# A recommender on one core: the score of each history row by three DVE operations a group, or one a slot

**Trace summary.** How to read it: one execution, slowest core, us unless ns; L and a number is a source line. 1 busy time by engine, 2 the same in 40 slices (tenths; PEclk the granted TensorE clock), 3 DMA queues, 4 the chain that set the end, 5 groups by cost and what they waited for, 6 DMA issues and landing times.

```text
span 966.2 us, 13806 instructions
## 1 busy us (share of the span) xinstructions
PE 612.2 (63%) x3161; PEld 487.2 (50%) x3161; DVE 500.0 (52%) x1327; ACT 349.2 (36%) x879; POOL 486.5 (50%) x580
## 2 busy tenths in 40 slices
PE   4344646457364646464646473574848289999998
PEld 3333334336243535353525262453636079888888
DVE  7463644434362636363635353543534527988648
ACT  3021232324041414141423241322314248787547
POOL 7537464644555554646536463736464534290026
PEclk8776676767676777676767785767768579999999
DMA  7112111111111111111111110111111110000000
GB/s 224 41 27 51 33 49 27 50 33 33 44 36 41 34 43 32 47 33 45 36 31 44 33 41 25 50 28 44 29 44 31 42 23 1 1 1 1 1 1 1
DMA packets 17229, 34.51 MB, mean 36 GB/s; under 512 B 8104, under 2 KB 8400, under 8 KB 17168
## 3 DMA queue, kind: packets, MB, share of 16 engines
q0 software_dynamic: 14208, 29.13, 12.2%
q1 hardware_dynamic: 2960, 4.67, 1.5%
HBM read 33.76 MB, written 0.01 MB: 35 GB/s over the span
## 4 chain that ended last, share of the span: by engine, by line
PE 46%; issue 25%; ACTq 8%; ACT 8%; another core or an unknown queue 7%; DVE 4%; DVEq 1%; POOL 0%; POOLq 0%
PE ps L1586 10%; PE ps L1510 8%; ACTq L1234 5%; PE ps L1481 5%; PE ps L1421 4%; ACT scaled L1234 4%; PE ps L1437 3%; PE ps L1523 3%; PE ps L1543 3%; PE ps L1490 2%; ACTq L1273 2%; ACT end_rows L1250 1%; PE ps L1601 1%; PE ps L1400 1%
## 5 line engine op out<-in xcount | busy, mean ns | idle before, releaser
L521 POOL DMA_INDIRECT rows<-in_L_rec_user_table_dram,slot_idx x432 | 407.5, 943 | 354.0 <-issue 140.7
L1234 ACT ACTIVATE scaled<-rows,work (+1 forms) x408 | 136.4, 402 | 229.9 <-issue 214.1
L1510 PE MATMUL ps<-scaled,ident 128*128 (+1 forms) x204 | 139.9, 786 | 102.7 <-ACT scaled L1234 62.9
L1481 PE MATMUL ps<-both_T,w 128*128 128x128 f32 x512 | 98.7, 336 | 140.0 <-issue 140.0
L1481 PEld LDWEIGHTS ps<-both_T,w 128*128 128x128 f32 x512 | 90.9, 250 | 161.7 <-issue 161.6
L835 DVE TENSOR_TENSOR prod<-rows,ps 128x512 f32<-128x512 f32 x122 | 83.3, 683 | 154.1 <-issue 79.0
L712 DVE SCALAR_TENSOR_TENSOR h<-ps,col_no 128x1024 f32<-128x1024 f32 (+1 forms) x34 | 39.2, 1160 | 161.0 <-ACT ranked L1197 111.9
L1510 PEld LDWEIGHTS ps<-scaled,ident 128*128 128x128 f32 x204 | 43.3, 246 | 150.0 <-issue 128.4
L1586 PE MATMUL ps<-h,w 128*128 128x256 f32 (+1 forms) x576 | 113.1, 356 | 0.0
L1586 PEld LDWEIGHTS ps<-h,w 128*128 128x128 f32 x576 | 99.5, 190 | 11.6
L841 DVE TENSOR_REDUCE work<-prod 128x512 f32 (+1 forms) x122 | 83.7, 686 | 15.0 <-issue 5.8
(11 more groups left out here) (230 smaller groups left out, 941.2 us busy)
## 6 DMA issues: line engine op xcount, KB each, us to landing
rows<-in_L_rec_user_table_dram,slot_idx POOLq DMA_INDIRECT x432
w<-in_L_rec_W_dram SPq DMA_DIRECT2D x1, 2048.0 KB
w<-in_L_rec_W_dram SPq DMA_DIRECT2D x1, 1536.0 KB
h<-in_r_history_users_dram SPq DMA_DIRECT2D x2, 400.0 KB, 3.4
wide<-in_L_rec_user_table_dram,own_idx POOLq DMA_INDIRECT x5
wide<-in_L_rec_item_table_dram,own_idx POOLq DMA_INDIRECT x5
last_row<-in_L_rec_user_table_dram SPq DMA_DIRECT2D x1, 64.0 KB
last_item<-in_L_rec_item_table_dram SPq DMA_DIRECT2D x1, 64.0 KB
```

The costliest lines, as they stand in the source:

```text
L521: nc.gpsimd.indirect_dma_start(rows[:, s, :], None, user_table, bass.IndirectOffsetOnAxis(slot_idx[:, s:s + 1], 0)).then_inc(landed[s], 16)
L1234: sc = nc.scalar.activation(to, rows_flat[:, bass.ds(at + j * D, D)], ACT.Copy, scale=score[:, bass.ds(pair + j, 1)])
L1481: nc.tensor.matmul(l1_ps[:, m, :], w1[:, k, m * P:(m + 1) * P], both_T[:, of:of + P], start=(k == 0 and m == blocks.start), stop=False, sk ...
L1510: mm = nc.tensor.matmul(ps[:, 1, :], ident[:, :], scaled[:, bass.ds(at, GROUP * D)], start=first, stop=False, skip_group_check=True)
```

**Starting point.**

| what | before |
|---|---|
| median of 3 runs | 970.48 us (967.05 to 981.17) |
| profiled execution | 968.01 us, span 966.2 us |
| busy, share of the span: TensorE | 612.2 us, 63% |
| DVE | 500.0 us, 52% |
| ScalarE | 349.2 us, 36% |
| GpSimd | 486.5 us, 50% |
| 432 gathers on GpSimd | 407.5 us, 943 ns each |
| last slot scored, at | 792.59 us into the span |
| layer 1's shift made, from | 800.96 us into the span |

**Reference program.**

```
items_emb = item_table[items]                     # 2048 x 128
user_emb = user_table[users]                      # 2048 x 128
hist_emb = user_table[history_users]              # 2048 x 100 x 128
scores = einsum('bhd,bd->bh', hist_emb, user_emb)
user_his_emb = einsum('bh,bhd->bd', scores, hist_emb)
x = concatenate([items_emb, user_his_emb, user_emb], axis=1)
x = dice(batchnorm(x @ W1 + b1, g1, be1), a1)     # 384 -> 1024
x = dice(batchnorm(x @ W2 + b2, g2, be2), a2)     # 1024 -> 512
return x @ W3 + b3
```

**Modification.** A group's score was made by a product of 128 x 512 numbers, a sum, and a comparison joined with a product. Now one small operation makes the four flags of a group, and each slot has one operation of its own that multiplies row, flag and user and writes the sum, after a wait for that slot alone. The last, shorter group of the last tile gets its flags early, its scores have a tile of their own, and its scaled rows go to another buffer. Layer 1's products of the last tile lie in four PSUM banks, two blocks in each, and are handed on per bank. The statistics of the first 14 tiles are written in as one more record, so that one aggregation gives mean and variance; the table load for the reciprocal root stands earlier on ScalarE; 10 filler calls stand behind the last product, not 20.

```diff
 def weigh(g, t, op, bound, feed=False, round_no=None):
-    hold(dve, arrived, g * GROUP + GROUP)
     at = bass.ds((g & (GROUPS - 1)) * GROUP, GROUP)
-    pair = bass.ds(g * GROUP + t * GROUP, GROUP)
-    nc.vector.tensor_tensor(prod[:, :, :], rows[:, at, :], user_now.unsqueeze(1).to_broadcast([P, GROUP, D]),
-                            ALU.mult).then_inc(multiplied, 1)
+    pair = g * GROUP + t * GROUP
+    if not (isinstance(g, int) and g + t == 0):
+        hold(dve, scored, g + t)
+    nc.vector.tensor_scalar(live[:, :], slot_no[:, bass.ds(g * GROUP, GROUP)], bound, None, op).then_inc(marked, 1)
     if round_no is not None:
         col = (round_no * TOP + begin[t + 1]).with_bounds(max_val=COLS - TOP)
         find_top(t + 1, sorted_before[t] + round_no)
-    hold(dve, multiplied, g + (t + 1))
-    nc.vector.tensor_reduce(raw[:, pair], prod[:, :, :], AX_X, ALU.add).then_inc(dotted, 1)
-    if round_no is not None:
-        hand_top(col, sorted_before[t] + round_no)
-    hold(dve, dotted, g + (t + 1))
-    nc.vector.scalar_tensor_tensor(score[:, pair], slot_no[:, bass.ds(g * GROUP, GROUP)], bound, raw[:, pair],
-                                   op, ALU.mult).then_inc(scored, 1)
+    hold(dve, marked, g + (t + 1))
+    for j in range(GROUP):
+        if j == 2 and round_no is not None:
+            hand_top(col, sorted_before[t] + round_no)
+        hold_apart(dve, arrived, g * GROUP + (j + 1))
+        dot = nc.vector.scalar_tensor_tensor(prod[:, j, :], rows[:, bass.ds((g & (GROUPS - 1)) * GROUP + j, 1), :].squeeze(1),
+                                             live[:, j:j + 1], user_now, ALU.mult, ALU.mult,
+                                             accum_out=score[:, bass.ds(pair + j, 1)])
+    dot.then_inc(scored, 1)
...
-idle_ps = ps[:, 0, 0:P]
+idle_ps = filler_ps
+last_l1_ps = [ps[:, (2, 5, 3, 0)[m // 2], (m % 2) * P:(m % 2 + 1) * P] for m in range(M1)]
...
 for m in range(M1):
-    if m % 4 == 0:
-        dve.wait_ge(l1_done, 2 * (TILES - 1) + m // 4 + 1)
-    nc.vector.bn_stats(stats1[:, m, TILES - 1, :], l1_ps[:, m, :]).then_inc(stats_done, 1)
+    if m % 2 == 0:
+        dve.wait_ge(l1_done, 2 * (TILES - 1) + m // 2 + 1)
+    nc.vector.bn_stats(stats1[:, m, TILES - 1, :], l1_of(TILES - 1, m)).then_inc(stats_done, 1)
...
-    nc.vector.bn_aggr(mv_end[:, m, :], stats1[:, m, TILES - 2:TILES, :].rearrange("p t s -> p (t s)")).then_inc(bn_step[0], 1)
+    nc.vector.bn_aggr(mv_end[:, m, :], joined[:, m, :]).then_inc(aggregated, 1)
...
-nc.vector.scalar_tensor_tensor(bn_v[:, :], mv[:, :, 1], float(TILES - 2) / 2, mv_end[:, :, 1], ALU.mult, ALU.add).then_inc(bn_step[0], 1)
...
-nc.scalar.activation(bn_r[:, :], bn_v[:, :], ACT.Abs_reciprocal_sqrt, bias=bn_eps[:, 0:1], scale=2.0 / TILES).then_inc(bn_rooted[0], 1)
+nc.scalar.activation(bn_r[:, :], mv_end[:, :, 1], ACT.Abs_reciprocal_sqrt, bias=bn_eps[:, 0:1]).then_inc(bn_rooted[0], 1)
```

More of the change, by code:

```diff
@@ L25 @@
 TOP = 8
-END_PARTS = ((0, 2), (2, 1))
+END_SLOTS = GROUP - 1
 OWN_SLOTS = 5
@@ L198, in recommender_kernel @@
         mv_end = sb("mv_end", [P, M1, 2])
-        bn_v = sb("bn_v", [P, M1])
         bn_r = sb("bn_r", [P, M1])
@@ L208, in recommender_kernel @@
         var_eps = sb("var_eps", [P, 1])
+        end_live = sb("end_live", [P, END_SLOTS])
+        live = sb("live", [P, GROUP])
+        end_score = sb("end_score", [P, END_SLOTS])
         bn_eps = sb("bn_eps", [P, 1])
@@ L252, in recommender_kernel, with l1_of @@
         l2_ps = [ps[:, 2 * i:2 * i + 2, :].rearrange("p a (m b) -> p (a m) b", b=CHUNK) for i in range(2)]
-        idle_ps = ps[:, 0, 0:P]
+        idle_ps = filler_ps
+        last_l1_ps = [ps[:, (2, 5, 3, 0)[m // 2], (m % 2) * P:(m % 2 + 1) * P] for m in range(M1)]
+        def l1_of(t, m):
+            return last_l1_ps[m] if t == TILES - 1 else l1_ps[:, m, :]
         avg_ps = [ps[:, 4 + 3 * i, 0:CHUNK] for i in range(2)]
@@ L316, in recommender_kernel @@
         last_ready = sem("last_ready")
-        multiplied = sem("multiplied")
-        dotted = sem("dotted")
+        marked = sem("marked")
         scored = sem("scored")
@@ L322, in recommender_kernel @@
         end_scaled = sem("end_scaled")
-        end_multiplied = sem("end_multiplied")
-        end_dotted = sem("end_dotted")
+        end_marked = sem("end_marked")
         end_scored = sem("end_scored")
@@ L852, in _, with mark_end, weigh_end @@
             next_slots = slots_of(1)
[L853 to L864, removed]
+            def mark_end(g, bound):
+                nc.vector.tensor_scalar(end_live[:, :], slot_no[:, bass.ds(g * GROUP, END_SLOTS)], bound, None,
+                                        ALU.is_lt).then_inc(end_marked, 1)
+            def weigh_end(g, t):
+                dve.wait_ge(end_marked, 1)
+                hold_apart(dve, scored, g + t)
+                for j in range(END_SLOTS):
+                    hold_apart(dve, arrived, g * GROUP + (j + 1))
+                    nc.vector.scalar_tensor_tensor(prod[:, j, :], rows[:, bass.ds((g & (GROUPS - 1)) * GROUP + j, 1), :].squeeze(1),
+                                                   end_live[:, j:j + 1], user_now, ALU.mult, ALU.mult,
+                                                   accum_out=end_score[:, j:j + 1]).then_inc(end_scored, 1)
             sorted_before = [first_rounds]
@@ L920, in _ @@
                     dve.wait_ge(stats_done, M1 * t)
+                    dve.wait_ge(bn_step[0], M1)
+                    nc.vector.memset(stats1[:, :, t - 2, 3], float((TILES - 2) * P)).then_inc(bn_step[0], 1)
+                    nc.vector.tensor_tensor(stats1[:, :, t - 2, 4], mv[:, :, 0], b1c, ALU.subtract).then_inc(bn_step[0], 1)
+                    nc.vector.tensor_scalar(stats1[:, :, t - 2, 5], mv[:, :, 1], float((TILES - 2) * P), None, ALU.mult).then_inc(bn_step[0], 1)
                     means = stats1[:, :, t - 1, :].rearrange("p m (h s) -> p m h s", s=3)[:, :, :, 1]
                     nc.vector.tensor_tensor(means, means, b1c.unsqueeze(2).to_broadcast([P, M1, 2]), ALU.subtract).then_inc(bn_step[0], 1)
+                    mark_end(g1, ends_f[:, t + 1:t + 2])
                     with dve.Fori(GROUPS, g1 - g0) as r:
@@ L966, in _ @@
                 else:
-                    weigh_end(g1, t, ends_f[:, t + 1:t + 2])
+                    weigh_end(g1, t)
             for m in range(M1):
-                if m % 4 == 0:
-                    dve.wait_ge(l1_done, 2 * (TILES - 1) + m // 4 + 1)
-                nc.vector.bn_stats(stats1[:, m, TILES - 1, :], l1_ps[:, m, :]).then_inc(stats_done, 1)
+                if m % 2 == 0:
+                    dve.wait_ge(l1_done, 2 * (TILES - 1) + m // 2 + 1)
+                nc.vector.bn_stats(stats1[:, m, TILES - 1, :], l1_of(TILES - 1, m)).then_inc(stats_done, 1)
@@ L974, in _ @@
+            n = M1 + 4
+            dve.wait_ge(bn_step[0], n)
+            joined = stats1.rearrange("p m t s -> p m (t s)")[:, :, (TILES - 3) * 6 + 3:TILES * 6]
             for m in range(M1):
                 dve.wait_ge(stats_done, M1 * (TILES - 1) + m + 1)
-                nc.vector.bn_aggr(mv_end[:, m, :], stats1[:, m, TILES - 2:TILES, :].rearrange("p t s -> p (t s)")).then_inc(bn_step[0], 1)
-            n = 2 * M1 + 1
-            dve.wait_ge(bn_step[0], n)
-            share = 2.0 / TILES
@@ L980, in _ @@
-            nc.vector.tensor_tensor(mv_end[:, :, 0], mv_end[:, :, 0], b1c, ALU.add).then_inc(bn_step[0], 1)
-            nc.vector.scalar_tensor_tensor(bn_v[:, :], mv[:, :, 1], float(TILES - 2) / 2, mv_end[:, :, 1], ALU.mult, ALU.add).then_inc(bn_step[0], 1)
-            dve.wait_ge(bn_step[0], n + 1)
-            nc.vector.tensor_tensor(bn_m[:, :], mv[:, :, 0], mv_end[:, :, 0], ALU.subtract).then_inc(bn_step[0], 1)
-            dve.wait_ge(bn_step[0], n + 3)
-            nc.vector.scalar_tensor_tensor(bn_r[:, :], bn_m[:, :], 1.0 - share, bn_m[:, :], ALU.mult, ALU.mult).then_inc(bn_step[0], 1)
@@ L987, in _ @@
-            nc.vector.scalar_tensor_tensor(bn_m[:, :], bn_m[:, :], 1.0 - share, mv_end[:, :, 0], ALU.mult, ALU.add).then_inc(bn_step[0], 1)
-            dve.wait_ge(bn_step[0], n + 4)
[L989 to L993, removed]
@@ L994, in _ @@
-            dve.wait_ge(bn_step[0], n + 7)
+                nc.vector.bn_aggr(mv_end[:, m, :], joined[:, m, :]).then_inc(aggregated, 1)
+            dve.wait_ge(aggregated, M1)
+            nc.vector.tensor_tensor(bn_m[:, :], mv_end[:, :, 0], b1c, ALU.add).then_inc(bn_step[0], 1)
+            dve.wait_ge(bn_step[0], n + 1)
+            nc.vector.tensor_tensor(bn_m[:, :], bn_m[:, :], g1c, ALU.mult).then_inc(bn_step[0], 1)
+            dve.wait_ge(bn_rooted[0], 1)
+            dve.wait_ge(bn_step[0], n + 2)
@@ L995, in _ @@
+            nc.vector.tensor_tensor(bn_m[:, :], bn_m[:, :], bn_r[:, :], ALU.mult).then_inc(bn_step[0], 1)
+            nc.vector.tensor_tensor(scale1[:, :], bn_r[:, :], g1c, ALU.mult).then_inc(bn_step[0], 1)
+            dve.wait_ge(bn_step[0], n + 4)
```

(44 more changed lines are left out.)

**Outcome.** New time over old: 1.071, so slower.

The kernel after takes 1,035.34 us (median of 9 runs, 1,030.12 to 1,036.77), the kernel before 965.69 us over 10 runs. The ratio is 1.071, with a 95% interval of 1.068 to 1.074. The prediction was 969 us, 948 to 1,010, with 0.32 for slower by over 2%. Ratios here leave disturbed executions out, so they can lie up to 1% from the quotient of the medians beside them.

What follows compares the result with a forecast made beforehand. The prediction took GpSimd's gather pace and once-a-tile stalls to bound the stream; from 966 us it took some 3 us off in the lead-in, 3 off in the stream, 5 back for added instructions, and stated 969 us, range 948 to 1,010.

Steps and rivals of the forecast that it cites:

- What bounds the stream: Table-row stream, about 700 of 966 us: GpSimd's gathers set 5.0 us a group; once-a-tile stalls hide 0.70 us instructions.
- GpSimd tells of four landed slots in one burst: Stream: landed slots are reported four together, so working slot by slot gains little there.
- DVE's scoring is hardly on that chain: Stream's stalls: ScalarE and TensorE at 0.70 us an instruction make the chain; faster scoring gives perhaps 0 to 5 us.
- The term that was mis-sized: DVE's added waits, increments and address arithmetic, 20 to 30 more a group, cheap where code is resident: 5 us back.
- strongest way to the other side: DVE's new code also at 0.70 us an instruction, four exposed steps in 16 tiles: 45 us, about 1,012 us.
- Code that is new to the engine: Claim that engines take 0.70 us an instruction, semaphore and register steps included, when executing new code.
- The durations: Scoring: each product of 128 x 128 takes about 0.34 us, four of them 1.4 us or a little more.
- the half microsecond that was to be won: Scoring of a group: scores come some 0.5 us earlier than with the three old operations.
- The lead-in: Before layer 1's shift: fewer small operations 0.6 us, per-bank statistics about 1, last slot and table load 1 to 2; together 3 us.

**Why the prediction was wrong.**

**The main cause.** The new scoring made the kernel 7.1% slower because it gives DVE's sequencer more than twice as many steps a group, 23 and not 9 in a quick group: each of the four slots has its own wait, increment and address arithmetic. While GpSimd gathers without a pause there are slow stretches, one or two in most tiles and mostly 8 to 16 us long in the kernel after, in which a step of a sequencer that falls into them takes 0.70 us and not some 0.1 us. There a slot costs DVE 3.7 to 4.3 us, so a group costs 15 us and more (an estimate from these), while GpSimd gathers a group in 5.0 us. The ring fills and GpSimd stops: its wait for freed rows rises from 93.7 to 277.1 us, that for DVE's indices falls from 100.7 to 5.2 us, and its idle time ahead of all gathers grows by 66 us, which is about the loss. That this is steps and not arithmetic is shown from both sides. Fourteen idle increments a group on the old three operations, which make 23 steps as well, made the kernel 5.6% slower (4.4 to 6.9%). Waiting once a group in place of four times, with all the new operations kept, takes 6 of the 23 steps away and brought the loss from 7.1% to 2.8% (2.1 to 3.4%). And with the stretches cut short by five increments behind each gather on GpSimd, the kernels with the old and the new scoring lie 1.4% apart.

**What bounds the stream: right.** The prediction said that DVE keeps to GpSimd's pace of 5.0 us a group, and that behind GpSimd's waits once a tile lie sequencer steps of 0.70 us. The kernel before shows these on ScalarE from 292.75 to 300.5 us, and the runs confirmed them as what the time hangs on. Its further reading, that GpSimd tells of four landed slots in one burst, holds only at times: before, four came from 278.58 to 278.87 us, and the next four from 281.53 to 284.07 us. Working slot by slot won nothing from that, as a wait for the whole group was quicker.

**"DVE's scoring is hardly on that chain": true before, and no longer after.** The prediction read from the kernel before that only ScalarE and TensorE are held by slow steps. That was so there: while ScalarE took 0.70 us a step from 285.7 to 300.5 us, DVE scored two groups in about 2 us each, with steps some 0.1 us apart, and took slow steps itself only from 297.7 us on. It didn't stay so with 23 steps a group. In the kernel after DVE is held in the stretches, while ScalarE, which now has long pauses, scaled four slots in 1.28 us in the middle of one (from 308.15 us). DVE's sequencer rose from 1% to 22% of the span on the chain, and ScalarE's fell from 8% to 1%. Why a stretch holds one engine and leaves another quick isn't shown.

**The term that was mis-sized.** This is the step that failed. The prediction put 5 us against the added instructions. With the new scoring alone the kernel measured 1.073 of before, so that term is some 70 us. The number of instructions was right: it was put at 20 to 30 more a group, and a quick group has 33 and not 13, operations and steps together. The price was wrong. The reason given was that resident code is cheap. At 0.09 us a step, 20 steps in about 120 groups would indeed be hidden below GpSimd's 5.0 us, but the groups that fall into a stretch decide. The prediction had a part of this as its strongest way to the other side, with 45 us and 1,012 us, counted as four exposed steps in each of 16 tiles, and its range ended at 1,010 us, just short of that way. 70 us would be about six such steps in a tile, but it isn't made up so: DVE's sequencer holds 22% of the span on the chain, and most of that stands where TensorE and ScalarE held it before.

**"Code that is new to the engine": not borne out.** The prediction laid the 0.70 us to new code. Increments in a short loop, with less code than fourteen in a row, cost more: 9.6% against 5.6%. In a stretch a turn of three steps took 1.45 us and not 0.36 us, so going round a loop is slow too. GpSimd, which goes round one loop through the whole stream, paid 0.70 us a step once it had five increments behind each gather. And the queues that bring code stood still: between 299.5 and 343 us of the kernel after, a time that holds two slow stretches of DVE (305.2 to 318.9 and 330.3 to 340.2 us), the only queue that moved a packet is that of the gathers. Its row of that window has packets, MB and share of the 16 DMA engines:

```profile
q0 software_dynamic: 803, 1.64, 14.6%
```

**The durations: right.** A product of 128 x 128 was put at 0.34 us and took 0.347 us. Its accumulator read, 0.082 us, was not counted. With quick steps the products are 0.47 us apart, and a score comes barely sooner than before: from the first product's start to the last read's end, 319.01 to 320.76 us, are 1.75 us, against 1.92 us for the old three operations. So the half microsecond that was to be won shrank to 0.2 us.

**The lead-in: right in kind, smaller.** 3 us were forecast. From the last aggregation's end to the shift there were six small operations from 799.42 us, and the shift began 1.54 us later. Now it begins 0.75 us after the first small operation. From the copy of the pooled rows to the shift it was 5.50 us (795.46 to 800.96) and is 4.39 us (859.12 to 863.51), so 1.1 us are won there. From the end of the last slot's score to the shift it was 8.37 us and is 7.04 us, 1.3 us less. With the rebuilt lead-in alone the kernel took 0.990 of before (0.981 to 0.998), which is 2 to 18 us less: that holds the 3 us, and it is more than the 1.3 us that the two traces show. Where the rest came from isn't known.

**What stays open.** Why a step takes 0.70 us. Three stretches that were looked at end about 2.5 us after GpSimd's last gather (316.38 to 318.9 us, 337.88 to 340.2 us; in the kernel before 298.0 to 300.5 us), and they got short when the gathers were held back. That ties them to gathers without a pause; what the sequencers and the gathers share wasn't tried. The Trainium skill ("Runtime: NRT & Kernel Launch", "Instruction fetch mechanics") says that a sequencer fetches its code ahead by DMA in blocks of 256 instructions and that this is mostly hidden. The trace agrees that fetches are few: one queue of them grew from 35 to 47 packets (0.29 to 0.39 MB), its transfers took 0.1% of the span, and with the increments on GpSimd it had 48 packets in the quickest run of the new scoring. In the two stretches of the kernel after between 299.5 and 343 us no such block moved at all, so there a step of 0.70 us isn't the fetch of one.

**What to carry to other kernels.**

Before many small operations replace a few large ones, count the sequencer's steps that come with them (waits, increments, addresses), and price those that fall into a slow stretch at the slowest step that the chain of waits shows anywhere, on whatever engine. Busy times would not have shown this loss: DVE's rose by 1.5%. Where one engine streams indirect gathers, look for stretches in which a sequencer steps slowly; here a wait once a group and a producer that slows itself in them were worth more than shorter arithmetic.

**What the runs showed of the hardware that was not expected.**

- Five semaphore increments behind each gather, 2,160 in all, took the old scoring from 954.78 to 888.49 us (ratio 0.931) and the new to 912.57 us (0.944). They cost nothing while steps are quick (gathers 1.25 us apart), and hold back the next gather by 2.46 us once steps are slow, which ends the stretch early.
- In a slow stretch straight increments cost 0.70 us each, and a loop turn of increment, register step and branch mostly 1.45 or 2.1 us, two or three such steps. Outside one it is about 0.09 us for an increment and 0.36 us for a turn.
- A slow stretch doesn't hold all engines at once. In the kernel before ScalarE took 0.70 us a step from 285.7 to 300.5 us, while DVE scored two groups in about 2 us each, with slow steps of its own only from 297.7 us on, and GpSimd issued gathers 1.25 us apart up to 291.5 us.
- No packet of a queue that brings code moved between 299.5 and 343 us of the kernel after, which holds two slow stretches.
- The slow step has the same length on ScalarE, DVE and GpSimd, 0.68 to 0.73 us.
